# A two-layer graph network on one core: four columns of each router block picked out of a table in SBUF instead of gathered

## The chip, the cores and the metric

The kernel runs on one core of a Trainium2 chip. Its time is the device time of one execution in microseconds (us). Three runs gave 3686.65, 3687.11 and 3687.81 us; the median is 3687.11. The engines are TensorE (PE), VectorE (DVE), ScalarE (ACT), GpSimd (POOL) and SyncE (SP), each with its own instruction stream, in order, held to the others by semaphores alone.

## What is computed

The first layer normalises 6,250 rows of 256, multiplies them with a matrix and sums the results over 200,000 edges. The second is a mixture of four experts, whose router is a graph attention over 131,072 edges and one loop for each node:

```
h     = (x @ W_gat).reshape(M, 4, 4)               # heads, experts
e     = leaky_relu((h*att_src).sum(-1)[src] + (h*att_dst).sum(-1)[dst], 0.2)
ee    = exp(e - segment_max(e, dst)[dst])
alpha = ee / (segment_sum(ee, dst)[dst] + 1e-16)
agg   = segment_sum(h[src] * alpha[..., None], dst) + b_gat
top 2 of mean over heads of layernorm(agg) -> weights w of two experts
out   = x + sum over experts: gate * (gelu(x @ W1 + b1) @ W2 + b2)
```

What an edge needs of its source is one row of 24 numbers: 16 of h, 4 source scores and 4 target scores. The router's table holds these rows for 50 x 128 = 6,400 nodes.

## The kernel before

The first stages (to about 2,180 us) sort the edges and do the first layer; their gathers are line 692. This change touches the last stage but for buffers, so only that is told here.

The router's table is computed at line 1523 into `table`, an SBUF tile of 128 partitions x 50 x 24 (1,200 columns): node 128*b + p lies in partition p, block b. It is also stored to DRAM (`tab_d`). The edges, sorted by target, lie as 128 partitions x 1,073 columns, and column by column each partition needs one table row. GpSimd fetches a column with one indirect DMA, 128 rows of 24 numbers (line 707, in `gather_block`). Columns go in blocks of 30 (`GW`): 36 blocks, the last one of 23. A chunk i holds three blocks (`GG`), and block k uses slot k mod 3 of `edge_ring`; a slot is gathered anew once its sums have been stored (`block_stored`) and VectorE has copied out the next indices (`slot_ready`).

VectorE works a block in `router_block` (lines 1582 to 1630): it waits for the block's gathers (`gat_in`), then does the scores, running maxima by scans, two differences (lines 1614 and 1615), waits for ScalarE's exponential of them (line 902, semaphores `block_expo` and `block_exp`), scales the rows and runs 20 scans (line 1628). SyncE then stores the sums.

Beside it run the experts. An `expert_chunk` covers 512 nodes and 4 experts. For each expert TensorE does the first product in 4 parts (line 1084, banks 0 and 1 in turn, ScalarE's Gelu at line 893 behind each part), then the second product with its bias (lines 1093 and 1094) in banks 2 and 3, then ScalarE copies the result out (line 898). Behind that copy of expert e = 0, 1, 2, in ScalarE's own order, stands the exponential of router block 3(i-1)+e; expert 3 has none. SyncE loads the next chunk's nodes when the last first product is done.

At the end the tails of the 128 partitions are joined, the sums of each node's last edge are gathered (line 724), the gates computed, and the experts' outputs weighted and added.

The functions that the change touches:

## Time and profile before

| | |
|---|---|
| median of three runs | 3687.11 us |
| profiled execution | 3684.18 us |
| its span, first to last instruction | 3682.4 us |
| instructions | 50,262 |
| mean granted TensorE clock | 0.847 |
| router stage | about 2,188 to 3,547 us |
| line 707 (router gathers) | 1,073, 1021.4 us busy |

The profile is of the profiled execution. Its page gives engine shares, the span in 40 slices, the chain that ended last, and groups of instructions. Busy times of different engines overlap; what the time is made of is read from the chain and from who waits for whom. A float32 product of TensorE shows as two records, so 8 records of line 1084 are four products. "PEclk" is the share of TensorE's full clock, 2.4 GHz, that was granted: 1.00 or, at 1.2 GHz, 0.50; a window that holds both gives a number between.

### The profile page before, as it was taken

To read this page: it belongs to the slowest core of one execution; us is meant where nothing else is said; L and a number is where in the kernel's file an instruction comes from. 1 tells how busy PE (TensorE), PEld (TensorE's weight loads), DVE (VectorE), ACT (ScalarE), POOL (GpSimd) and SP (SyncE) were. 2 spreads that over 40 slices of the span, in tenths; PEclk is the share of its full clock that TensorE was granted. 3 is DMA by queue.
4 is the path that set the end of the run, shared out by engine and by line. 5 is a ranking of instruction groups with operands and counts; after the bars stand their busy time and mean duration, and the time that the engine had idled before them with its cause. 6 is when DMAs were issued, how large, how long until landed. Compare 5 with 4: busy or idle time off the path is not lost.

```text
span 3682.4 us, 50262 instructions
## 1 busy us (share of the span) xinstructions
PE 2496.6 (68%) x8581; PEld 1541.0 (42%) x8581; DVE 2058.2 (56%) x5644; ACT 1424.8 (39%) x4241; POOL 2636.3 (72%) x2760
## 2 busy tenths in 40 slices
PE   3777767776767766667666668776557676576746
PEld 2444444454444444444444445443334333343425
DVE  8868788877776777777767653323222222323246
ACT  4357666654444444444444313222122221222214
POOL 3467777777777777777777767777777777777761
PEclk8878999888888888888888868998888888898978
DMA  5134444444444444444444442222212222222236
GB/s 160 45 105 116 116 115 114 115 110 115 116 116 116 116 115 116 116 116 116 115 115 115 125 121 74 50 47 41 45 35 45 46 45 41 40 45 41 50 127 251
DMA packets 183449, 346.81 MB, mean 94 GB/s; under 512 B 50076, under 2 KB 115813, under 8 KB 183248
## 3 DMA queue, kind: packets, MB, share of 16 engines
q0 software_dynamic: 111008, 238.19, 26.9%
q1 hardware_dynamic: 70976, 105.23, 8.0%
q8 instruction: 78, 1.28, 0.1%
q14 instruction: 123, 1.01, 0.1%
q10 hardware_dynamic: 1264, 1.11, 0.1%
HBM read 284.17 MB, written 60.17 MB: 94 GB/s over the span
## 4 chain that ended last, share of the span: by engine, by line
POOL 39%; DMA 23%; issue 18%; DVE 7%; PE 7%; SPq 4%; ACT 1%; DVEq 0%; POOLq 0%; ACTq 0%
POOL big L707 28%; DMA gathered<-h_d,big 22%; POOL gathered L692 10%; PE ps L1046 4%; SPq L540 4%; POOL big L724 1%; DVE big L1469 1%; PE ps L967 1%; ACT junk L768 1%; DVE big L1158 1%; DVE big L1159 1%; DVE big L1198 1%; PE ps L989 0%; DVE big L1188 0%; DVE big L1742 0%
## 5 line engine op out<-in xcount | busy, mean ns | idle before, releaser
L692 POOL DMA_INDIRECT gathered<-h_d,big x1564 | 1485.3, 950 | 493.3 <-issue 279.4
L1046 PE MATMUL ps<-gathered,mid 128*128 x3512 | 1275.5, 499 | 572.3 <-SPq L537 336.5
L707 POOL DMA_INDIRECT big<-tab_d,big x1073 | 1021.4, 952 | 327.0 <-issue 327.0
L1046 PEld LDWEIGHTS ps<-gathered,mid 128*128 128x128 f32 x3512 | 723.5, 228 | 942.2 <-issue 813.1
L1084 PE MATMUL ps<-late,weights 128*128 128x512 f32 (+1 forms) x832 | 411.0, 645 | 390.2 <-ACT gathered L893 383.4
L1469 DVE TENSOR_TENSOR big<-big,ps 128x280 f32 x878 | 387.7, 442 | 373.0 <-PE ps L1046 357.8
L757 ACT ACTIVATE ps<-big 128x576 f32<-128x576 f32 (+3 forms) x342 | 222.2, 650 | 668.7 <-DVEq L1509 606.4
L1598 DVE COPY big<-flags 128x30 int32 x33 | 6.4, 192 | 797.0 <-DMA big<-tab_d,big 797.0
L1446 DVE SCALAR_TENSOR_TENSOR mid<-ps,big,step_rows 128x256 f32<-128x256 f32 x878 | 415.1, 473 | 37.9 <-DVE big L1159 22.8
L1084 PEld LDWEIGHTS ps<-late,weights 128*128 128x128 f32 x832 | 166.9, 216 | 610.5 <-ACT gathered L893 413.8
L1093 PE MATMUL ps<-weights,gathered 128*128 128x256 f32 x1568 | 391.1, 392 | 39.1 <-ACT gathered L893 39.1
L849 ACT ACTIVATE oh_lo<-digit_axis,big 128x128 bf16<-128x128 f32 x1024 | 395.4, 386 | 0.0
L848 ACT ACTIVATE oh_hi<-digit_axis,big 128x64 bf16<-128x64 f32 x1024 | 341.1, 333 | 31.9 <-PE ps L1052 31.8
L1093 PEld LDWEIGHTS ps<-weights,gathered 128*128 128x128 f32 x1568 | 282.3, 190 | 158.2 <-ACT gathered L893 80.3
L1455 DVE BATCH_NORM_STATS2 big<-big x580 | 247.8, 427 | 103.4 <-DVE big L1159 32.0
L1158 DVE TENSOR_TENSOR big<-big,ps 128x576 f32<-128x576 f32 (+3 forms) x342 | 249.8, 730 | 12.7 <-ACT ps L757 12.0
L1159 DVE TENSOR_TENSOR big<-big,ps 128x576 f32<-128x576 f32 (+3 forms) x342 | 249.6, 730 | 0.0
L898 ACT ACTIVATE mid<-ps 128x1024 f32<-128x1024 f32 (+1 forms) x52 | 50.6, 974 | 510.0 <-PE ps L1094 510.0
L893 ACT ACTIVATE gathered<-ps,b1s 128x512 f32<-128x512 f32 (+1 forms) x208 | 133.9, 661 | 196.5 <-PE ps L1084 195.6
L843 ACT ACTIVATE step_rows<-big 128x2 f32 x878 | 165.3, 190 | 68.6 <-DVE mid L1446 43.5
L1052 PE MATMUL ps<-oh_hi,oh_lo 128*128 128x64 bf16 x1024 | 171.5, 205 | 0.0
L1052 PEld LDWEIGHTS ps<-oh_hi,oh_lo 128*128 128x128 bf16 x1024 | 112.2, 110 | 93.3 <-issue 11.9
(307 smaller groups left out, 1935.6 us busy)
## 6 DMA issues: line engine op xcount, KB each, us to landing
gathered<-h_d,big POOLq DMA_INDIRECT x1564, 2.8
y_d<-mid SPq DMA_DIRECT2D x48, 512.0 KB, 2.8
big<-tab_d,big POOLq DMA_INDIRECT x1073, 2.4
sums_d<-big SPq DMA_DIRECT2D x35, 360.0 KB, 2.3
weights<-y_d SPq DMA_DIRECT2D x12, 1024.0 KB, 9.5
h_d<-gathered SPq DMA_DIRECT2D x25, 280.0 KB, 2.2
xT_d<-gathered SPq DMA_DIRECT2D x25, 256.0 KB
big<-in_x SPq DMA_DIRECT2D x3, 2048.0 KB, 10.2
```

The source lines that it names most:

```text
L692: nc.gpsimd.indirect_dma_start(gathered[:, n % RING, t, :], None, h_d[:, :], bass.IndirectOffsetOnAxis(ap=tile_cols[c][:, at:at + 1], axis ...
L707: nc.gpsimd.indirect_dma_start(edge_ring[:, g, q, :], None, tab_d[:, :], bass.IndirectOffsetOnAxis(ap=gat_slot[:, g, q:q + 1], axis=0)).th ...
L848: nc.scalar.activation(oh_hi[:, q % HQ, :], digit_axis[:, 0:64], ACT.Sign, bias=dig_hi[:, q:q + 1])
L849: nc.scalar.activation(oh_lo[:, q % HQ, :], digit_axis[:, :], ACT.Sign, bias=dig_lo[:, q:q + 1]).then_inc(digit_ready, 1)
L1046: last = nc.tensor.matmul(ps_step[k % PRING], onehot[:, k % RING, t, :], flat[:, bass.ds(slot + t * DX, DX)], start=(t == 0), stop=(t == W ...
L1052: nc.tensor.matmul(ps_hist, oh_lo[:, q % HQ, :], oh_hi[:, q % HQ, :], start=False, stop=False).then_inc(digit_done, 1)
L1084: last = nc.tensor.matmul(bank(f % 2)[:, 0:T], w1s[:, e, k, f * P:(f + 1) * P], xc[:, 0:tiles, k * P:(k + 1) * P], start=(k == 0), stop=(k ...
L1093: nc.tensor.matmul(y, hidden[:, e % 2, f, n * P:(n + 1) * P], w2s[:, e, f, :], start=(f == 0), stop=False)
L1158: V.tensor_tensor(tlo, lo, hi, ALU.min)
L1159: last = V.tensor_tensor(thi, lo, hi, ALU.max)
L1446: V.scalar_tensor_tensor(out=onehot[:, k % RING, :, :], in0=ps_iota.unsqueeze(1).to_broadcast([P, WIN, P]), scalar=block_base[:, k:k + 1], ...
L1469: V.tensor_tensor(nodes[:, bass.ds(col, DX)], nodes[:, bass.ds(col, DX)], ps_step[k % PRING], ALU.add).then_inc(step_added, 1)
```

## The change

Of each block from 1 to 34 only 26 columns are gathered; the last 4 (`PICKS`) are picked out of `table` in SBUF. The node's index is split into its low digit (the partition) and its high digit (which of the 50 blocks). While it works block k, VectorE prepares block k+1: it compares the low digits with 0..127 to four one-hot tiles (`low_hot`), TensorE transposes them into bank 7, ScalarE copies them to `low_hot_t`, and TensorE multiplies each with the whole table (three products, 512 + 512 + 176 columns) into `ps_pick`. VectorE multiplies that product with a mask of the high digit and sums over the 50 blocks, which leaves the wanted row, and copies the four rows into the block's last columns at the start of the next block. Block 0 is gathered whole, the last block too.

The places in the streams: VectorE's one-hot tiles stand ahead of its wait for the block's gathers, the masks and sums behind the block's last copy. On TensorE the transposes stand between an expert's first and second product; pick 0 behind the second product; picks 1 to 3 behind the next expert's first product, for the third block of a chunk behind the first product of the next chunk's expert 0. Pick m waits until the sum of pick m-1 is done (`rows_chosen`). On ScalarE the copy of the turned tiles stands ahead of the copy of the expert's output. `oh_hi`, `oh_lo` and `junk` of the first stages, the mask's products and the picked rows share a new buffer `scratch`; the digits lie in `stats`. The diff, without the loops' new bounds for buffers and semaphores:

```diff
     BLOCK_WAITS = 9
+    PICKS = 4
+    PREPS = GG * NCH - 2
...
-        junk = sb("junk", [P, RAW_W[1]], BF16)
+        scratch = sb("scratch", [P, 64 * HQ // 2 + P * HQ // 2 + (RAW_W[1] + 1) // 2])
+        oh_hi = scratch[:, 0:64 * HQ // 2].bitcast(BF16).rearrange("p (q c) -> p q c", q=HQ)
+        oh_lo = scratch[:, 64 * HQ // 2:(64 + P) * HQ // 2].bitcast(BF16).rearrange("p (q c) -> p q c", q=HQ)
+        junk = scratch[:, (64 + P) * HQ // 2:].bitcast(BF16)[:, 0:RAW_W[1]]
+        products = scratch[:, 0:NBP * ROW].rearrange("p (n f) -> p n f", f=ROW)
+        picked_rows = scratch[:, NBP * ROW:NBP * ROW + PICKS * ROW].rearrange("p (m f) -> p m f", f=ROW)
...
+        low_hot = step_iota[:, 0:PICKS * P].rearrange("p (m c) -> p m c", m=PICKS)
+        low_hot_t = step_iota[:, PICKS * P:2 * PICKS * P].rearrange("p (m c) -> p m c", m=PICKS)
...
+        pick_at = stats[:, :, :].rearrange("p n s -> p (n s)")
+        LISTED = GG * NCH - 1
+        low_of = pick_at[:, 0:LISTED * PICKS]
+        high_of = pick_at[:, LISTED * PICKS:2 * LISTED * PICKS]
+        listed = lambda a: a[:, 0:LISTED * GW].rearrange("p (b q) -> p b q", q=GW)[:, :, GW - PICKS:GW]
+        ps_pick = ps[:, 4 * 512:4 * 512 + NBP * ROW]
...
-                gather_block(0, g, GW, True)
+                gather_block(0, g, GW - PICKS if g else GW, True)
             with pool.Fori(1, NCH - 1) as i:
                 for g in range(GG):
-                    gather_block(i, g, GW, False)
+                    gather_block(i, g, GW - PICKS, False)
             for g in range(GG):
-                gather_block(NCH - 1, g, block_width(NCH - 1, g), False)
+                gather_block(NCH - 1, g, GW - PICKS if g < GG - 1 else LAST_W, False)
...
+                    if e in picks:
+                        act.wait_ge(low_turned, (i - 1) * GG + e + 1)
+                        nc.scalar.activation(low_hot_t, bank(7)[:, 0:PICKS * P].rearrange("p (m c) -> p m c", m=PICKS),
+                                             ACT.Copy).then_inc(low_copied, 1)
...
-                expert_chunk(i, CHT, False, True)
+            with act.Fori(1, NCH) as i:
+                expert_chunk(i, CHT, False, True, range(GG))
+            expert_chunk(NCH, CHT, False, True, range(1))
...
+            def pick(j, m):
+                pe.wait_ge(rows_chosen, j * PICKS + m + 1)
+                flat_table = table.rearrange("p n f -> p (n f)")
+                for a in range(0, NBP * ROW, 512):
+                    b = min(a + 512, NBP * ROW)
+                    last = nc.tensor.matmul(ps_pick[:, a:b], low_hot_t[:, m, :], flat_table[:, a:b], start=True, stop=True)
+                last.then_inc(rows_picked, 1)
+
+            def expert_chunk(i, tiles, first, picks=(), rest=()):
...
                         last.then_inc(up_done, 1)
+                    j = (i - 1) * GG + e
+                    if e in rest:
+                        for m in range(1, PICKS):
+                            pick(j - 1, m)
+                    if e in picks:
+                        pe.wait_ge(low_ready, j + 1)
+                        for m in range(PICKS):
+                            last = nc.tensor.transpose(bank(7)[:, m * P:(m + 1) * P], low_hot[:, m, :], ident[:, :])
+                        last.then_inc(low_turned, 1)
                     pe.wait_ge(act_done, (i * EXP + e + 1) * FC)
                     if not (first and e == 0):
                         pe.wait_ge(y_copied, i * EXP + e)
@@ -1093,10 +1130,15 @@
                             nc.tensor.matmul(y, hidden[:, e % 2, f, n * P:(n + 1) * P], w2s[:, e, f, :], start=(f == 0), stop=False)
                         last = nc.tensor.matmul(y, ones[0:1, :], b2s[0:1, e, :], start=False, stop=True)
                     last.then_inc(down_done, 1)
+                    if e in picks:
+                        pe.wait_ge(low_copied, j + 1)
+                        pick(j, 0)
 
             expert_chunk(0, REST, True)
-            with pe.Fori(1, NCH + 1) as i:
-                expert_chunk(i, CHT, False)
+            expert_chunk(1, CHT, False, range(GG), range(1, GG))
+            with pe.Fori(2, NCH) as i:
+                expert_chunk(i, CHT, False, range(GG), range(GG))
+            expert_chunk(NCH, CHT, False, range(1), range(2))
...
+                    if low.shape[1] > 1:
+                        for where, index in ((low_of, low), (high_of, at)):
+                            done(V.tensor_copy(where.rearrange("p (b m) -> p b m", m=PICKS), listed(index)))
...
-            def router_block(i, g, more, width=GW):
+            def router_block(i, g, more, width=GW, picked=True, prepares=True):
                 k = i * GG + g
                 over_heads = lambda a: a.unsqueeze(2).to_broadcast([P, width, HEADS])
                 first, reset, going = b_first[:, 0:width], b_reset[:, 0:width], b_in[:, 0:width]
@@ -1593,7 +1638,14 @@
                     dve.wait_ge(block_steps, k * BLOCK_WAITS + waits[0])
 
                 rows = edge_ring[:, g, 0:width, :]
-                dve.wait_ge(gat_in[g], i * (16 * GW) + 16 * width)
+                if prepares:
+                    for m in range(PICKS):
+                        last = V.tensor_scalar(low_hot[:, m, :], iota_c[:, :], low_of[:, bass.ds((k + 1) * PICKS + m, 1)], None, ALU.is_equal)
+                    last.then_inc(low_ready, 1)
+                dve.wait_ge(gat_in[g], i * (16 * (GW - PICKS)) + 16 * (width - PICKS if picked and g else width))
+                if picked:
+                    dve.wait_ge(rows_chosen, k * PICKS + 1)
+                    V.tensor_copy(rows[:, GW - PICKS:GW, :], picked_rows)
                 if more:
                     V.tensor_copy(gat_slot[:, g, :], edge_idx[:, bass.ds((k + GG) * GW, GW)]).then_inc(slot_ready, 1)
                 V.tensor_copy(first, starts[:, bass.ds(k * GW, width)])
@@ -1629,14 +1681,28 @@
                 after(last)
                 V.tensor_copy(carry_sum, rows[:, width - 1, 0:NS]).then_inc(block_summed, 1)
                 assert waits[0] == BLOCK_WAITS
+                if prepares:
+                    for m in range(PICKS):
+                        at = k * PICKS + m
+                        dve.wait_ge(rows_picked, at + 1)
+                        dve.wait_ge(rows_chosen, at + 1)
+                        V.scalar_tensor_tensor(out=products, in0=iota_c[:, 0:NBP].unsqueeze(2).to_broadcast([P, NBP, ROW]),
+                                               scalar=high_of[:, bass.ds((k + 1) * PICKS + m, 1)],
+                                               in1=ps_pick.rearrange("p (n f) -> p n f", f=ROW),
+                                               op0=ALU.is_equal, op1=ALU.mult).then_inc(rows_masked, 1)
+                        dve.wait_ge(rows_masked, at + 1)
+                        V.tensor_reduce(picked_rows[:, m, :], products.rearrange("p n f -> p f n"), axis=AX.X, op=ALU.add).then_inc(rows_chosen, 1)
 
             dve.wait_ge(table_stored, 16)
-            with dve.Fori(0, NCH - 1) as i:
+            dve.sem_inc(rows_chosen, 1)
+            for g in range(GG):
+                router_block(0, g, True, GW, g > 0)
+            with dve.Fori(1, NCH - 1) as i:
                 for g in range(GG):
                     router_block(i, g, True)
 
             for g in range(GG):
-                router_block(NCH - 1, g, False, block_width(NCH - 1, g))
+                router_block(NCH - 1, g, False, block_width(NCH - 1, g), g < GG - 1, g == 0)
 
 
             dve.wait_ge(block_summed, GG * NCH)
```

## Rows read from the trace of the kernel before

**Rows 1.** The page, parts 1 and 5: busy us (share) xcount; idle before, releaser.

```profile
PE 2496.6 (68%) x8581; PEld 1541.0 (42%) x8581; DVE 2058.2 (56%) x5644; ACT 1424.8 (39%) x4241; POOL 2636.3 (72%) x2760
...
L1093 PEld LDWEIGHTS ps<-weights,gathered 128*128 128x128 f32 x1568 | 282.3, 190 | 158.2 <-ACT gathered L893 80.3
```

**Rows 2.** The chain of waits from 2180 us on, its shares by line.

```profile
by line: POOL big L707 67.4%; issue 23.6%; POOL big L724 3.0%; DVE big L1742 1.0%; DMA gathered<-y_d 0.9%; PE ps L1123 0.4%; DMA big<-sums_d,end_idx 0.4%; DVE big L1628 0.2%; DVE big L1749 0.2%; DMA big<-tab_d,big 0.2%; DMA sums_d<-big 0.1%
```

**Rows 3.** Line 707: count, ns min/median/max, first and last start.

```profile
L707 POOL DMA_INDIRECT big<-tab_d,big x1073: 940/944/1374, 2187.9 to 3535.1; - x179
```

**Rows 4.** VectorE in order of time, one router block: start, us, instruction [idle before].

```profile
2604.30 0.18 DVE L1598 COPY big<-flags 128x30 int32 x1 [25.58 <-DMA big<-tab_d,big]
...
2608.99 0.22 DVE L1617 COPY big<-big 128x120 f32<-128x120 f32 x1 [0.47 <-ACT big L902]
...
2614.61 0.18 DVE L1630 COPY big<-big 128x20 f32<-128x20 f32 x1
...
2642.08 0.18 DVE L1598 COPY big<-flags 128x30 int32 x1 [27.29 <-DMA big<-tab_d,big]
```

**Rows 5.** VectorE in order of time, ahead of the first router block.

```profile
2223.58 0.28 DVE L1569 TENSOR_SCALAR big<-iota_c,head_node 128x128 f32<-128x128 f32 x1
```

**Rows 6.** TensorE in order of time, in the first stage, behind pauses.

```profile
74.10 1.11 PE L991 MATMUL ps<-ident,big 128*128 128x128 f32 x4 [3.97 <-DVEq L1211]
...
75.86 2.23 PE L967 MATMUL ps<-gathered 128*128 128x304 f32 x4
...
117.67 0.66 PE L991 MATMUL ps<-ident,big 128*128 128x128 f32 x4 [2.87 <-DVEq L1211]
...
118.59 1.19 PE L967 MATMUL ps<-gathered 128*128 128x304 f32 x4
```

**Rows 7.** TensorE in order of time, beside the router blocks.

```profile
2617.20 1.99 PE L1093 MATMUL ps<-weights,gathered 128*128 128x256 f32 x8 [0.78 <-ACT gathered L893]
...
2627.39 3.70 PE L1084 MATMUL ps<-late,weights 128*128 128x512 f32 x8
...
2648.80 5.29 PE L1084 MATMUL ps<-late,weights 128*128 128x512 f32 x8 [17.71 <-ACT gathered L893]
...
2665.06 7.13 PE L1084 MATMUL ps<-late,weights 128*128 128x512 f32 x16
```

**Rows 8.** VectorE's lines by form: out<-in xcount | busy us, mean ns | idle.

```profile
L1158 DVE TENSOR_TENSOR big<-big,ps 128x576 f32<-128x576 f32 x210 | 157.2, 749 | 2.6 <-ACT ps L757 1.9
...
L1660 DVE SCALAR_TENSOR_TENSOR big<-iota_c,head_node,big 128x1225 f32<-128x1225 f32 x1 | 1.5, 1496 | 0.0
...
L1719 DVE TENSOR_REDUCE big<-big 128x132 f32<-128x528 f32 x1 | 1.0, 1048 | 0.0
...
L1708 DVE TENSOR_REDUCE big<-big 128x33 f32<-128x528 f32 x1 | 0.7, 706 | 0.0
...
L1719 DVE TENSOR_REDUCE big<-big 128x64 f32<-128x256 f32 x1 | 0.6, 587 | 0.0
...
L1708 DVE TENSOR_REDUCE big<-big 128x16 f32<-128x256 f32 x1 | 0.4, 421 | 0.0
```

**Rows 9.** ScalarE in order of time, at block 0 and at a later block.

```profile
2271.66 0.40 ACT L902 ACTIVATE big<-big 128x240 f32<-128x240 f32 x1
...
2627.58 1.02 ACT L898 ACTIVATE mid<-ps 128x1024 f32<-128x1024 f32 x1 [10.43 <-PE ps L1094]
...
2628.62 1.28 ACT L902 ACT_TABLE_LOAD   x1
...
2646.34 0.40 ACT L902 ACTIVATE big<-big 128x240 f32<-128x240 f32 x1 [16.44 <-DVE big L1615]
```

**Rows 10.** VectorE in order of time, the end of the last block.

```profile
3546.59 0.18 DVE L1630 COPY big<-big 128x20 f32<-128x20 f32 x1
```

**Rows 11.** Two windows: us, busy PE, PEld, DVE, ACT, POOL; PEclk; DMA share; GB/s.

```profile
2648.80:2651.00 2.20, 2.20 (x3) 1.17 (x4) 2.20 (x12) 0.53 (x1) 1.70 (x2) 0.50 0.13 9
2665.00:2683.00 18.00, 17.22 (x57) 9.89 (x56) 2.88 (x14) 3.77 (x5) 13.73 (x15) 1.00 0.20 39
```

More of the change, by code:

```diff
@@ L232, in gnn_ffn_kernel @@
         onehot = mid[:, :].rearrange("p (r t c) -> p r t c", r=RING, t=WIN)
-        junk = sb("junk", [P, RAW_W[1]], BF16)
+        scratch = sb("scratch", [P, 64 * HQ // 2 + P * HQ // 2 + (RAW_W[1] + 1) // 2])
[4 more added lines that the diff above has]
+        picked_rows = scratch[:, NBP * ROW:NBP * ROW + PICKS * ROW].rearrange("p (m f) -> p m f", f=ROW)
         yst = mid[:, :].rearrange("p (s n c) -> p s n c", s=2, n=CHT)
-        step_iota = sb("step_iota", [P, C_STEPS[1]])
+        step_iota = sb("step_iota", [P, max(C_STEPS[1], 2 * PICKS * P, 4 * P)])
+        low_hot = step_iota[:, 0:PICKS * P].rearrange("p (m c) -> p m c", m=PICKS)
+        low_hot_t = step_iota[:, PICKS * P:2 * PICKS * P].rearrange("p (m c) -> p m c", m=PICKS)
         xn = flat[:, 0:4 * D].rearrange("p (u c) -> p u c", u=2)
@@ L254, in gnn_ffn_kernel @@
         zero_bf = sb("zero_bf", [P, P], BF16)
-        oh_hi = sb("oh_hi", [P, HQ, 64], BF16)
-        oh_lo = sb("oh_lo", [P, HQ, P], BF16)
         digit_axis = sb("digit_axis", [P, P])
@@ L351, in gnn_ffn_kernel @@
         gat_in = [s(f"gat_in{g}") for g in range(GG)]
+        low_ready, low_turned, low_copied = s("low_ready"), s("low_turned"), s("low_copied")
+        rows_picked, rows_masked, rows_chosen = s("rows_picked"), s("rows_masked"), s("rows_chosen")
         xc_in, up_done, act_done, down_done, y_copied = (s("xc_in"), s("up_done"), s("act_done"),
@@ L649, in _ @@
                            allow_small_or_imprecise_dtypes=True).then_inc(consts, 1)
-            nc.gpsimd.iota(step_iota[:, :], [[1, C_STEPS[1]]], base=0, channel_multiplier=0,
+            nc.gpsimd.iota(step_iota[:, 0:C_STEPS[1]], [[1, C_STEPS[1]]], base=0, channel_multiplier=0,
                            allow_small_or_imprecise_dtypes=True).then_inc(consts, 1)
@@ L885, in _, with expert_chunk @@
             copy_xT2(UNITS - 1, 0, False)
-            def expert_chunk(i, tiles, first, blocks):
+            def expert_chunk(i, tiles, first, blocks, picks=()):
                 for e in range(EXP):
@@ L904, in _ @@
             expert_chunk(0, REST, True, False)
-            with act.Fori(1, NCH + 1) as i:
-                expert_chunk(i, CHT, False, True)
+            with act.Fori(1, NCH) as i:
+                expert_chunk(i, CHT, False, True, range(GG))
+            expert_chunk(NCH, CHT, False, True, range(1))
             act.wait_ge(run_expo, 1)
@@ L1074, in _ @@
             turn_x(UNITS - 1, 0, xn2_ready, xn2_turned, False, xT2_ready)
-            def expert_chunk(i, tiles, first):
+            def pick(j, m):
[6 more added lines that the diff above has]
+            def expert_chunk(i, tiles, first, picks=(), rest=()):
                 T = tiles * P
```

## The prediction, made before the changed kernel was run

> **What bounds the kernel now.** I read the page's list of engine shares first [rows 1]: GpSimd leads with 72%, but no engine is near full, so the share alone names no bound. The chain of waits over the router stage does [rows 2]: of the last 1,502 us, 67% are line 707's gathers and 24% "issue", the short pause that follows each of them. The gathers' own rows [rows 3] show 1,073 of them, starting from 2187.9 to 3535.1, and behind each a pause of 0.3 us that nothing explains: (3535.1 − 2187.9) / 1,072 = 1.257 us from one to the next, without a gap over a ring that is three blocks deep. So a block of 30 columns costs 30 × 1.257 = 37.7 us, and two neighbouring blocks on VectorE [rows 4] do lie 37.8 us apart, 10.5 us of it work and 27.3 us waiting for gathers to land. That wait is the room in which the change puts its work. In the same room TensorE and ScalarE run one expert for each block, and a fourth between every third block and the next.
>
> **What is removed.** Blocks 1 to 34 lose 4 gathers each, 136 in all. At 1.257 us that is 171 us of GpSimd time; 26 gathers take 32.7 us. If gathers still set the pace, all of it is won.
>
> **What is added.** For each of these 34 blocks VectorE makes four one-hot rows, TensorE turns them, ScalarE copies them out (512 columns, beside the expert's second product), and then four times TensorE multiplies one against the whole 1,200-column table, VectorE masks the product by the high digit and reduces it to one row of 24. The prices, each from the nearest row:
> - One-hot rows: line 1569 is the same operation on 128 columns and took 0.28 us [rows 5]: four of them, overlapping a little, take 1.0 us with the hand-over.
> - Turning: four 128x128 transposes took 0.66 us at full clock [rows 6]; with a hand-over of 0.05 and a first weight load of 0.19 [rows 1], 0.9 us.
> - One product: four 128x512 products took 3.70 us [rows 7], 1.8 ns a column, so 1,200 columns 2.17 us; with the weight load and hand-overs 2.5 us.
> - The mask: 1,225 elements with the same repeated first operand took 1.50 us [rows 8], so 1.47 us. The new one reads PSUM; line 1158, which does so too, took 0.75 us for 576 elements, no more for each, so I keep the value.
> - The reduction of 1,200 elements, read with a step of 24: contiguous reductions took 0.421 us for 256 elements and 0.706 for 528, so 1.05 ns an element on a base of 0.15 us. Reductions that read with a step took 0.587 and 1.048 for the same sizes (line 1719; lines 1715 and 1720 lie within 4% of it): 1.70 ns an element [rows 8]. The change reads with a step, so 0.15 + 1,200 × 1.70 ns = 2.2 us; bounds 1.41 us, at the contiguous rate, and 2.3 us.
>
> The page "VectorE: DVE Perf Modes" of the Trainium skill (perf-mode tier table) gives a reduction the plain rate, one element per cycle, whatever it reads. By it the estimate is 1.4 us instead of 2.2; the contiguous rows agree, the stepped rows do not, so I go by the stepped rows and keep the rule as a rival.
>
> VectorE's extra work is then 1.0 + 0.2 (copying the rows in) + 4 × 3.75 (mask, reduction, two hand-overs) = 16 us a block. On top of 10.5 us that would fit into 32.7. What decides is the order in which the engines must do it.
>
> **The order.** The product buffer is one, so product m+1 waits for reduction m: a round is 2.5 + 3.75 = 6.25 us. TensorE issues products 1 to 3 of a block inside the *next* expert, after its first product and ahead of its second; so that expert's second product cannot start until VectorE has finished the picks. Behind it are queued that expert's transposes (waiting for VectorE's next one-hot rows), ScalarE's copy of its output, and, behind that on ScalarE, the exponential that VectorE needs in the next block. In the kernel before all this was done some 16 us ahead: ScalarE loaded its table and sat waiting for VectorE [rows 9]. After the change it is in series. From the moment VectorE starts a block (0.0), gathers long landed:
>
> 1.0 one-hot rows; 1.9 transposes; the second product takes 10.2 us (2617.20 to 2627.39 [rows 7]), and ScalarE starts its copy at 12.3; copy 1.02, table load 1.28, exponential 0.40 with their small gaps [rows 9]: 15.0. VectorE's work behind the exponential is 5.8 us (2608.99 to 2614.79 [rows 4]): 20.8. First mask and reduction (their product was done at 14.4): 24.6. TensorE meanwhile did the next expert's first product, to 21.7, so it is ready: three rounds, 43.3 us. The 4.2 us of router work in front of the exponential hide beside the second product.
>
> Behind every third block, TensorE has expert 3 to do before it reaches products 1 to 3: first product to 21.8, 0.8 us for ScalarE, second product to 32.7, and the next expert's first product of 7.13 us [rows 7]: 39.85. VectorE idles from 24.6. Three rounds: 58.6 us.
>
> So three blocks take 2 × 43.3 + 58.6 = 145 us, where the gathers ask for 3 × 32.7 = 98 and took 113 before. GpSimd falls idle; the stage gets a new bound, a loop through VectorE, TensorE and ScalarE.
>
> **The sum.** Block 0's exponential waits for the first chunk's expert 0 as before (done at 2272.1 [rows 9]), now 0.9 us later: VectorE's work behind it to 2278.7, picks 3.75 + 3 × 6.25: 2301.3. Blocks 1 to 33 are followed by picks, 11 of them of the third kind: 22 × 43.3 + 11 × 58.6 = 1,597 us, to 3898.5. Block 34 has no picks but TensorE's delayed second product (16.0 us), block 35 a whole expert between the two exponentials (19.0 us): 3933.5, where before the last copy ended at 3546.8 [rows 10]. What follows hangs on the same events and keeps its 3682.4 − 3546.8 = 135.6 us: 4069 us of span.
>
> **The clock.** These are durations at 2.4 GHz, granted share 1.00 while experts run on end [rows 11]. After TensorE's long pauses the share is 0.50 [rows 11], 1.2 GHz, and four products take 5.3 us instead of 3.70 [rows 7]: 1.7 us. The new pauses are 3 to 5 us. Early in the kernel nine groups of four transposes follow pauses of 2.4 to 4.3 us; seven began at the low level (1.1 us, as behind 3.97), two kept the high one (0.66, as behind 2.87) [rows 6]. At the low level a product costs 1.9 us more (304-column products 2.23 against 1.19 [rows 6]). Places in a block behind such a pause: rounds 2 and 3 and the start of the next transposes, 1.9 + 1.9 + 1.7 = 5.5 us; seven ninths of it 4.3 us; 33 blocks, 142 us. Bounds: none, and all of it with round 1 too, 5.5 × 33 + 1.9 × 22 = 223 us.
>
> Span 4069 + 142 = 4211. The profiled execution took 3684.18 us for a span of 3682.4, and the median of the runs shown is 3687.1, 4.7 above the span: 4,215 us, 14% slower.
>
> At nothing I count the two copies of index digits in the first stage (VectorE, under 1 us beside line 692's gathers), the moved buffers, and the one-hot copy on ScalarE (0.6 us, with 9 us until the second product ends). If that cover went, it would add 34 × 0.6 = 20 us.
>
> **Rivals.**
> - *The gathers still set the pace* (faster): each block then takes 32.7 us, and 136 × 1.257 = 171 us go: 3,516 us. For it: VectorE's 27 us fit the block. Against it: it holds only if the path of 43 us falls below 32.7, so if TensorE's second product ran ahead of the picks; by the code it stands behind them. No change at all would need an average of 37.7 us where I have 48.4 and more. Chances 6% and 2%.
> - *The reduction streams one element per cycle*: 0.78 us less for each pick on the path, four in the first kind and three in the third (the first is done while VectorE waits): 22 × 3.1 + 11 × 2.3 + 3 = 97 us, so 4,118 us. 18%. For it the contiguous rows, against it all the stepped ones.
> - *The clock stays up in the picks*: 4,073 us; with the rival above 3,976. For it the two groups that kept it, and 40% busy in the picks; against it the other seven. 14%.
> - *Expert 3 doesn't stand in the way*, as its work fits where TensorE waits: every block takes 43.3 us, 11 × 15.3 = 168 us less, 4,047 us. Against it TensorE's order. 5%.
>
> **How the numbers follow.** My forecast 55%, its own range 4,150 to 4,300. The range that takes in the three slower rivals, two together at the low end and all clock losses at the high end (4,215 + 81, and 2.3 us reductions: 4,310), is 3,970 to 4,310; left out are the fast side (8%) and about 10% of surprises. 0.2%, about 7 us, is what a measurement can tell from no change. Faster 6%, same 2%, slower 92%.
>
> **What would show it.** In the changed profile GpSimd's share falls to near 60% and line 707 leaves the chain; VectorE's wait for gathers is gone and in its place it waits for TensorE's products and ScalarE's exponential; VectorE's block starts lie about 43 to 49 us apart twice and 59 to 64 us the third time; reductions show 2.2 us, masks 1.47; products follow each other at 6.3 us, or 8 where the clock is low. I am wrong if VectorE's blocks still begin with a long wait for the gathers, or if ScalarE's exponential comes within a few us of line 1615 as before.

## The result and the profile after

The changed kernel takes 4428.44 us (median of four runs, 4425.82 to 4430.85) against 3687.46 for the kernel before (four runs, 3686.65 to 3688.94): a ratio of 1.201, 95% interval 1.199 to 1.203. It is slower, as forecast, but by 741 us, where 528 were predicted; 4,428 lies 118 us above the top of the range. The profiled execution has a span of 4428.9 us.

The page after the change, parts 1, 2 and 5 (columns as in [rows 1], the second line the granted clock in 40 slices):

```profile
PE 3040.5 (69%) x9533; PEld 1818.8 (41%) x9533; DVE 2691.4 (61%) x6088; ACT 1448.8 (33%) x4275; POOL 2498.0 (56%) x2624
...
PEclk9888988988888888888777778777777787777787
...
L722 POOL DMA_INDIRECT big<-tab_d,big x937 | 885.6, 945 | 1116.6 <-issue 761.7
...
L1101 PE MATMUL ps<-late,step_iota 128*128 128x512 f32 (+1 forms) x816 | 489.0, 758 | 415.8 <-DVE scratch L1694 415.8
...
L1689 DVE SCALAR_TENSOR_TENSOR scratch<-iota_c,stats,ps 128x1200 f32<-128x1200 f32 x136 | 199.1, 1464 | 583.5 <-PE ps L1101 582.7
...
L1694 DVE TENSOR_REDUCE scratch<-scratch 128x24 f32<-128x1200 f32 x136 | 412.7, 3035 | 4.6
...
L1669 DVE COPY big<-big 128x120 f32<-128x120 f32 (+1 forms) x36 | 8.1, 224 | 486.2 <-ACT big L921 486.2
```

GpSimd has fallen from 72% to 56%, and line 722 (line 707 before [rows 3]) has 1,117 us of gaps. The mask costs the 1.47 us that were forecast; the reduction costs 3.04 us, not 2.2. VectorE's long waits are now 583 us for the products (line 1101) and 486 us for the exponential (line 921). The chain of waits from 2180 us to the end, where 67.4% were gathers [rows 2]:

```profile
by line: PE ps L1130 20.1%; PE ps L1101 19.4%; DVE scratch L1694 12.7%; DVE scratch L1689 8.1%; PE ps L1112 7.8%; issue 6.8%; PE ps L1131 5.8%; DVE big L1680 4.3%; POOL big L739 2.0%; PE ps L1122 1.6%; ACT L921 1.4%; DMA xT_d<-gathered 1.1%
```

No gather of the router is left in it. It is made of the experts' second products (lines 1130 and 1131), the column products, that is the products of a turned one-hot tile with the table (line 1101), the reductions and the masks. VectorE in order of time, the marks of one block of the third kind and of the two that follow (compare [rows 4]):

```profile
2716.47 0.87 DVE L1643 TENSOR_SCALAR step_iota<-iota_c,stats 128x128 f32<-128x128 f32 x4
...
2735.12 0.22 DVE L1669 COPY big<-big 128x120 f32<-128x120 f32 x1 [13.61 <-ACT big L921]
...
2740.88 1.46 DVE L1689 SCALAR_TENSOR_TENSOR scratch<-iota_c,stats,ps 128x1200 f32<-128x1200 f32 x1
...
2761.59 1.46 DVE L1689 SCALAR_TENSOR_TENSOR scratch<-iota_c,stats,ps 128x1200 f32<-128x1200 f32 x1 [16.17 <-PE ps L1101]
...
2770.69 1.46 DVE L1689 SCALAR_TENSOR_TENSOR scratch<-iota_c,stats,ps 128x1200 f32<-128x1200 f32 x1 [4.57 <-PE ps L1101]
...
2784.24 0.86 DVE L1643 TENSOR_SCALAR step_iota<-iota_c,stats 128x128 f32<-128x128 f32 x4
...
2840.36 0.87 DVE L1643 TENSOR_SCALAR step_iota<-iota_c,stats 128x128 f32<-128x128 f32 x4
...
2893.96 0.86 DVE L1643 TENSOR_SCALAR step_iota<-iota_c,stats 128x128 f32<-128x128 f32 x4
```

The blocks take 67.8, 56.1 and 53.6 us; the sum had 58.6 and twice 43.3, before the clock's share, and 59 to 64 and twice 43 to 49 with it. Rounds are 9.1 us (2761.59 to 2770.69), not 6.3, nor the 8 forecast for a low clock. TensorE in the same block (compare [rows 7]):

```profile
2717.39 1.12 PE L1122 MATMUL ps<-ident,step_iota 128*128 128x128 f32 x4 [5.52 <-DVE step_iota L1643]
2718.30 3.62 PE L1130 MATMUL ps<-weights,gathered 128*128 128x256 f32 x8
...
2723.00 3.51 PE L1130 MATMUL ps<-weights,gathered 128*128 128x256 f32 x8
...
2727.07 1.99 PE L1130 MATMUL ps<-weights,gathered 128*128 128x256 f32 x8
...
2732.16 2.28 PE L1101 MATMUL ps<-late,step_iota 128*128 128x512 f32 x6
...
2759.26 2.18 PE L1101 MATMUL ps<-late,step_iota 128*128 128x512 f32 x6
2766.18 4.37 PE L1101 MATMUL ps<-late,step_iota 128*128 128x512 f32 x6 [4.74 <-DVE scratch L1694]
2775.28 4.37 PE L1101 MATMUL ps<-late,step_iota 128*128 128x512 f32 x6 [4.73 <-DVE scratch L1694]
```

The same product takes 2.2 us straight behind other work and 4.37 behind a pause of 4.7. Behind a pause of 5.5 us the transposes and the first two of the second product's four tiles are slow too (3.62 and 3.51 us against 1.99), so that this product takes 13.9 us instead of 10.2; in every third block only the first tile is. Windows over the slow start, over a column product behind other work and over one behind a pause show the level (columns as in [rows 11], PEclk third from the end):

```profile
2717.40:2726.50 9.10, 9.10 (x23) 6.34 (x23) 3.87 (x19) 0.60 (x1) 2.44 (x3) 0.52 0.06 5
2759.30:2761.40 2.10, 2.10 (x7) 0.91 (x5) 0.00 (x0) 0.69 (x1) 1.77 (x2) 1.00 0.13 12
2766.20:2770.50 4.30, 4.30 (x6) 1.82 (x6) 0.00 (x0) 0.00 (x0) 3.08 (x5) 0.50 0.10 9
```

The slow start and the slow product ran at the clock's low level, 1.2 GHz (0.52 and 0.50 granted), the fast product at the high level, 2.4 GHz (1.00).

### The profile page after: what moved, and what is told of

It reads as the page before. It is cut to its first block, busy times and chain, and to the rows that moved or that the text cites. A ratio compares the mean times of both kernels' runs of the same rounds, so it can differ in the third digit from the quotient of the medians.

```text
span 4428.9 us, 53010 instructions
## 1 busy us (share of the span) xinstructions
PE 3040.5 (69%) x9533; PEld 1818.8 (41%) x9533; DVE 2691.4 (61%) x6088; ACT 1448.8 (33%) x4275; POOL 2498.0 (56%) x2624
## 4 chain that ended last, share of the span: by engine, by line
PE 32%; DMA 21%; DVE 20%; issue 10%; POOL 10%; SPq 3%; ACT 3%; DVEq 1%; ACTq 0%; POOLq 0%
DMA gathered<-h_d,big 19%; PE ps L1130 10%; PE ps L1101 10%; POOL gathered L707 9%; DVE scratch L1694 6%; DVE scratch L1689 4%; PE ps L1112 4%; SPq L555 3%; PE ps L1131 3%; PE ps L1066 2%; DVE big L1680 2%; POOL big L739 1%; ACT scratch L783 1%; PE ps L987 1%; PE ps L1122 1%
## 5 line engine op out<-in xcount | busy, mean ns | idle before, releaser
L722 POOL DMA_INDIRECT big<-tab_d,big x937 | 885.6, 945 | 1116.6 <-issue 761.7
L1101 PE MATMUL ps<-late,step_iota 128*128 128x512 f32 (+1 forms) x816 | 489.0, 758 | 415.8 <-DVE scratch L1694 415.8
L1689 DVE SCALAR_TENSOR_TENSOR scratch<-iota_c,stats,ps 128x1200 f32<-128x1200 f32 x136 | 199.1, 1464 | 583.5 <-PE ps L1101 582.7
L1101 PEld LDWEIGHTS ps<-late,step_iota 128*128 128x128 f32 x816 | 213.1, 278 | 706.8 <-DVE scratch L1694 461.5
L1130 PE MATMUL ps<-weights,gathered 128*128 128x256 f32 x1568 | 479.6, 459 | 12.3 <-ACT gathered L908 12.3
L1694 DVE TENSOR_REDUCE scratch<-scratch 128x24 f32<-128x1200 f32 x136 | 412.7, 3035 | 4.6
L1130 PEld LDWEIGHTS ps<-weights,gathered 128*128 128x128 f32 x1568 | 343.1, 230 | 130.3 <-issue 54.8
L864 ACT ACTIVATE scratch<-digit_axis,big 128x128 bf16<-128x128 f32 x1024 | 395.3, 386 | 0.0
L1112 PE MATMUL ps<-late,weights 128*128 128x512 f32 (+1 forms) x832 | 350.1, 574 | 9.0 <-DMA late<-xT_d 6.6
L863 ACT ACTIVATE scratch<-digit_axis,big 128x64 bf16<-128x64 f32 x1024 | 341.0, 333 | 32.7 <-PE ps L1072 32.2
```

Of the source, the lines that this page charges most:

```text
L722: nc.gpsimd.indirect_dma_start(edge_ring[:, g, q, :], None, tab_d[:, :], bass.IndirectOffsetOnAxis(ap=gat_slot[:, g, q:q + 1], axis=0)).th ...
L863: nc.scalar.activation(oh_hi[:, q % HQ, :], digit_axis[:, 0:64], ACT.Sign, bias=dig_hi[:, q:q + 1])
L864: nc.scalar.activation(oh_lo[:, q % HQ, :], digit_axis[:, :], ACT.Sign, bias=dig_lo[:, q:q + 1]).then_inc(digit_ready, 1)
L1101: last = nc.tensor.matmul(ps_pick[:, a:b], low_hot_t[:, m, :], flat_table[:, a:b], start=True, stop=True)
L1112: last = nc.tensor.matmul(bank(f % 2)[:, 0:T], w1s[:, e, k, f * P:(f + 1) * P], xc[:, 0:tiles, k * P:(k + 1) * P], start=(k == 0), stop=(k ...
L1130: nc.tensor.matmul(y, hidden[:, e % 2, f, n * P:(n + 1) * P], w2s[:, e, f, :], start=(f == 0), stop=False)
```

## The experiments

The theory after the first trace: the order of the engines is as forecast, and the miss is two sizes, the reduction and the clock. The rival to each part is told in the expectations. Each edit is against the changed kernel unless it says otherwise. The runs e1 to e7 are single executions, those named with c are medians of four. Runs of the kernel before beside them gave 3692.36 us (one, beside e1, e2, e3 and e6), 3685.12 (median of seven, beside e4, e7, c2 and c3r) and 3686.49 (median of seven, beside e5 and c4r): 10 us between all of them, where no difference from the changed kernel that is read below is under 190 us.

### The reduction without its step: e1_contig

VectorE turns the table once, so that a column's 50 nodes lie beside each other.

```diff
-        products = scratch[:, 0:NBP * ROW].rearrange("p (n f) -> p n f", f=ROW)
+        products = scratch[:, 0:NBP * ROW].rearrange("p (f n) -> p f n", n=NBP)
...
+            done(V.tensor_copy(products, table.rearrange("p n f -> p f n")))
+            done(V.tensor_copy(table.rearrange("p n f -> p (n f)"), scratch[:, 0:NBP * ROW]))
...
-  V.tensor_reduce(picked_rows[:, m, :], products.rearrange("p n f -> p f n"), ...
+  V.tensor_reduce(picked_rows[:, m, :], products, ...
```

> The table is turned once, so that the 50 blocks of one feature lie side by side; mask and reduction then read without a step. Theory: the reduction of 1,200 elements takes 3.03 us in the changed kernel because it reads with a step of 24 numbers; read in order it takes 1.41 us (line 1708's 1.05 ns an element on a base of 0.15). The loop gets 4 x 1.6 us shorter behind blocks of the first two kinds and 3 x 1.6 us behind those of the third: 22 x 6.5 + 11 x 4.9 + 6 = 203 us, so about 4,225 us. Rival: it is slow because the mask has only just written what it reads, or because of the work beside it; then it stays near 3.0 us and the time near 4,428.

Measured: 4196.97 us. VectorE's lines by form:

```profile
L1689 DVE SCALAR_TENSOR_TENSOR scratch<-iota_c,stats,ps 128x1200 f32<-128x1200 f32 x136 | 199.1, 1464 | 568.6 <-PE ps L1101 567.7
L1694 DVE TENSOR_REDUCE scratch<-scratch 128x24 f32<-128x1200 f32 x136 | 190.8, 1403 | 4.6
```

The step cost 3.035 − 1.403 = 1.63 us a reduction, and its removal gave 231 us: 125 reductions on the path (22 × 4 + 11 × 3 + 4) make 204. TensorE's pauses became shorter with it, but most of the products behind them stayed at 3.7 to 4.4 us. The rival, a wait for what the mask has just written, falls: the mask still writes it just before.

### TensorE kept busy while it waits: e2_warm

Filler products of 512 columns, whose output nobody reads, ahead of each wait for a reduction or for the one-hot rows.

```diff
+            def keep_busy(count):
+                for _ in range(count):
+                    nc.tensor.matmul(bank(7), ident[:, :], table.rearrange("p n f -> p (n f)")[:, 0:512], start=True, stop=True)
...
                         for m in range(1, PICKS):
+                            if m > 1 or e:
+                                keep_busy(3)
                             pick(j - 1, m)
+                        if e in picks:
+                            keep_busy(4)
```

> TensorE does three further products of 512 columns (into bank 7, read by nobody) ahead of each wait for a reduction, and four ahead of its wait for the one-hot rows. Theory: the products cost 4.37 us instead of 2.2, and the second product 13.9 us instead of 10.2, because TensorE's clock falls in the pauses; with the pauses filled it stays at the high level, and a block loses 3 x 2.1 + 3.6 = 10 us: 33 x 10 = 330 us, about 4,100 us. Rival: the low level has another reason; then the further products take 1.8 us each, three of them outlast the pause of 4.7 us by 0.7, and the time rises by some 60 us to 4,490.

Measured: 4194.15 us: 234 less, but not the 330 expected: the fillers end some 2 us before the wait does, and in part of the blocks the second product still began low. The mean granted clock rose from 0.810 to 0.892. TensorE in order of time:

```profile
2730.49 0.66 PE L1130 MATMUL ps<-ident,step_iota 128*128 128x128 f32 x4 [2.09 <-DVE step_iota L1651]
2730.98 2.90 PE L1138 MATMUL ps<-weights,gathered 128*128 128x256 f32 x8
...
2757.66 2.28 PE L1101 MATMUL ps<-late,step_iota 128*128 128x512 f32 x6 [1.58 <-DVE scratch L1702]
...
2764.69 3.26 PE L1101 MATMUL ps<-late,step_iota 128*128 128x512 f32 x6 [2.17 <-DVE scratch L1702]
```

The products are at 2.28 us behind a gap of 1.6 us, one is slower behind 2.2, and the first tile of the second product shown here still takes 2.90. The fillers delay no product, since a rest of the wait stands behind them.

### Both at once: e7_both

The two edits together.

> The changed kernel with both of the things that the prediction mis-sized taken away at once: the table lies with a column's nodes beside each other (mask and reduction read without a step) and TensorE multiplies filler columns while it waits. If the two misses are the whole of it, and the order of the work is as forecast, the time is what the prediction's own sum gives for a full clock and a reduction of 1.40 us: 4069 - 125 x 0.8 = 3969, plus some 25 for the fillers that stand ahead of a product and the rounds in which the clock is still low: 3,970 to 4,040 us. The rival: the two overlap (a short pause does not let the clock fall, so that the fillers bring nothing more than the short reduction brought): 4,150 to 4,197 us.

Measured: 3937.64 us (span 3935.6), some 30 below the expected range. The prediction's own sum with the full clock and a reduction of 1.40 us gives a span of 3,969, 33 more: it has 40.1 us for a block of the first two kinds and 56.2 for the third, and they took 39.2 and 54.5. The granted clock was 1.00 from 2,310 to 3,720 us, where the changed kernel had 0.76 from 2,188 to 4,330. TensorE's groups here (busy us, mean ns | idle before):

```profile
L1138 PE MATMUL ps<-weights,gathered 128*128 128x256 f32 x1568 | 387.9, 390 | 12.3 <-ACT gathered L908 12.3
...
L1101 PE MATMUL ps<-late,step_iota 128*128 128x512 f32 (+1 forms) x816 | 309.2, 515 | 35.3 <-DVE scratch L1702 35.3
...
L1139 PE MATMUL ps<-b2s,ones 1*128 1x256 f32 x392 | 136.0, 426 | 0.0
...
L1130 PE MATMUL ps<-ident,step_iota 128*128 128x128 f32 x136 | 22.2, 286 | 15.0 <-DVE step_iota L1651 15.0
```

The groups of the changed kernel that answer to the first, third and fourth of them:

```profile
L1130 PE MATMUL ps<-weights,gathered 128*128 128x256 f32 x1568 | 479.6, 459 | 12.3 <-ACT gathered L908 12.3
...
L1131 PE MATMUL ps<-b2s,ones 1*128 1x256 f32 x392 | 147.5, 458 | 0.0
...
L1122 PE MATMUL ps<-ident,step_iota 128*128 128x128 f32 x136 | 37.4, 430 | 181.9 <-DVE step_iota L1643 181.9
```

The same counts, so the differences are the clock: 489.0 − 309.2 = 180 us in the column products, (479.6 + 147.5) − (387.9 + 136.0) = 103 in the second products, 15 in the transposes, 298 in all. A low product costs 4.37 − 2.28 = 2.09 us more, so some 86 of the 136 were low. The products that follow a pause number 22 × 3 + 11 × 2 = 88, and in the changed kernel's trace each of them took over 3 us.

### The order undone: e3_inter

The same instructions in another order: pick 1 alone stays ahead of the second product, pick 2 stands in its middle, pick 3 and the transposes behind it, and on ScalarE the copy of the turned one-hot rows stands behind the output copy.

```diff
                     if e in rest:
-                        for m in range(1, PICKS):
-                            pick(j - 1, m)
-                    if e in picks:        # transposes
-                        ...
+                        pick(j - 1, 1)
...
+                        if n == 1 and e in rest and PICKS > 2:
+                            pick(j - 1, 2)
                     last.then_inc(down_done, 1)
+                    if e in rest:
+                        for m in range(3, PICKS):
+                            pick(j - 1, m)
+                    if e in picks:        # transposes
+                        ...
```

> Same instructions, another order on TensorE and ScalarE: an expert's second product comes between the picks (pick 1 ahead of it, pick 2 in its middle, pick 3 and the transposes behind it), and ScalarE copies the turned one-hot rows behind the expert's output. Theory: the stage is bound by the order, the second product standing behind all picks. Then the exponential is ready when VectorE wants it and the masks hide the second product: from a block's start 5.4 us to the exponential, 0.5 for it, 5.8 behind it, four times 4.55 for mask and reduction and three products of 2.5 us between: 38 us a block, about 53 for the third, and about 3,860 us in all. Rival: VectorE's own work (some 30 us a block) and the clock set the pace and the order nothing: within 50 us of 4,428.

Measured: 3881.44 us, 547 less. VectorE in order of time:

```profile
2730.56 1.02 DVE L1646 TENSOR_SCALAR step_iota<-iota_c,stats 128x128 f32<-128x128 f32 x4
...
2735.94 0.22 DVE L1672 COPY big<-big 128x120 f32<-128x120 f32 x1 [0.47 <-ACT big L921]
...
2764.55 1.47 DVE L1692 SCALAR_TENSOR_TENSOR scratch<-iota_c,stats,ps 128x1200 f32<-128x1200 f32 x1 [18.32 <-PE ps L1101]
...
2783.22 0.86 DVE L1646 TENSOR_SCALAR step_iota<-iota_c,stats 128x128 f32<-128x128 f32 x4
...
2819.92 0.86 DVE L1646 TENSOR_SCALAR step_iota<-iota_c,stats 128x128 f32<-128x128 f32 x4
...
2856.68 1.01 DVE L1646 TENSOR_SCALAR step_iota<-iota_c,stats 128x128 f32<-128x128 f32 x4
```

The wait for the exponential is 0.47 us again, as it was before the change [rows 4]; two blocks take 36.7 us, and the third kind 52.7, 18.3 of it behind expert 3. The reduction is still 3.0 us here: three quarters of the loss hang on the order, which also lets the clock rise, as the second product fills TensorE's pauses. Of the 547 us some 195 are the clock (the busy times of TensorE's groups are that much shorter); pick 0, behind the transposes and their pause of 5.5 us, still takes up to 4.36 us. What the moves on TensorE and the one on ScalarE are worth by themselves was not run. The Trainium skill's page "TensorE: Matmul & The Clock Gate" (section "Loop structure matters more than you think") says that it is the loop nest that keeps products warm, by having them follow each other without waits. The traces agree: 4.37 us behind pauses in the changed kernel, 2.28 here for the products set between tiles, with a mean granted clock of 0.860 against 0.810.

### One link of the loop: e5_expfirst

ScalarE's exponential ahead of the same expert's output copy instead of behind it; three lines moved.

> The changed kernel with one thing moved: ScalarE takes a block's exponential before the output copy of the same expert instead of behind it. The theory (the exponential's place is a part of the loop): in the trace of the changed kernel the first mask of a block starts at 2740.88, 6.5 us behind the end of its product (2732.16 + 2.28), because VectorE got the exponential at 2735.1; taken earlier, the first reduction ends some 6 us sooner, the product of column 1 then waits for the first product of the next expert alone (until 2741.3 instead of 2745.4) and has no pause ahead of it, so that it runs at the full clock: 4.1 + 2.1 us for each of 22 blocks of the first two kinds, the third kind still waits for expert 3: 4,290 to 4,340 us. The rival (the second product that stands between the transposes and column 0 sets the loop alone, and the exponential hides beside it): 4,420 to 4,435 us.

Measured: 4234.8 us: 194 less, beyond the expected 90 to 140. Three blocks take 160.5 us (2624.28 to 2784.71), 17 less than 177.5. VectorE in order of time:

```profile
2677.20 0.22 DVE L1669 COPY big<-big 128x120 f32<-128x120 f32 x1 [0.47 <-ACT big L916]
...
2688.40 1.46 DVE L1689 SCALAR_TENSOR_TENSOR scratch<-iota_c,stats,ps 128x1200 f32<-128x1200 f32 x1 [5.47 <-PE ps L1101]
```

TensorE in order of time, the start of a second product:

```profile
2739.57 3.57 PE L1130 MATMUL ps<-weights,gathered 128*128 128x256 f32 x8
...
2743.70 2.00 PE L1130 MATMUL ps<-weights,gathered 128*128 128x256 f32 x8
```

The first mask now waits for its product, not for the exponential, so that link was in the loop. About half of the gain is clock: the column products are busy for 434 us instead of 489, the second products for 586 instead of 627. Only the first tile of a second product is low (3.57, then 2.00), where the changed kernel had two in two blocks of three. Why it rises sooner here, behind a pause of the same 5.5 us, isn't settled.

### Two columns: e4_two

```diff
-    PICKS = 4
+    PICKS = 2
```

> The changed kernel with two columns picked on chip instead of four, all else as it is. GpSimd keeps 28 gathers a block, 28 x 1.257 = 35.2 us. The theory (the loop through TensorE's order and ScalarE binds, with rounds of 7 to 9 us): a block of the first two kinds loses two rounds against the 54 to 56 us measured, so 35 to 38 us, and the third kind, which waits some 16 us for expert 3, 47 to 58 us; three blocks 115 to 125 us against 113 before: 3,700 to 3,810 us. The rival (GpSimd's gathers set the pace again as soon as the loop is shorter than they are): 35.2 us a block, 3,605 us.

Measured: 3775.43 us; three blocks take 119.5 us (2530.74 to 2650.25), against 3 × 37.7 before [rows 3]. The gathers that are left would need 3 × 35.2 = 105.6 us. So the loop binds with two columns too, in the third kind of block (49.3 us); the other two kinds, at 34.8 and 35.4 us, are at about the gathers' pace.

### What a step costs: e6_probe

Against the kernel before: six reductions ahead of the first router block, with outputs that nobody uses. They read 1,056 to 1,200 elements: sums over 50 without a step, with a step of 24 and of 25; over 300 with a step of 4; over 4 with a step of 24 and of 132.

> The kernel before, and six reductions one after the other on VectorE ahead of its first router block, where it waits over 40 us for ScalarE; time unchanged within 10 us of 3,687. Sums over 50: read in order, read with a step of 24 numbers, with a step of 25; sums over 300 with a step of 4; sums over 4 with a step of 24 and of 132. Theory (the price is the step, and grows with the length of the sum): 1.4 us in order, 3.0 us with 24 and with 25, near 3 us also for the sums over 300, 2.0 us for both sums over 4 (1.70 ns an element, as line 1719). Rival 1 (24 is a special step): 25 comes to 2.2 us or less. Rival 2 (the buffer just written or the neighbours, not the step): all 50-sums take the same.

Measured: 3688.98 us, no change to the kernel. VectorE by form, in that order (the first row is the first two together, 1403 and 3037 ns):

```profile
L1650 DVE TENSOR_REDUCE big<-late 128x24 f32<-128x1200 f32 x2 | 4.4, 2220 | 0.1
...
L1650 DVE TENSOR_REDUCE big<-flags 128x24 f32<-128x1200 f32 x1 | 2.4, 2399 | 0.0
...
L1650 DVE TENSOR_REDUCE big<-late 128x4 f32<-128x1200 f32 x1 | 2.3, 2300 | 0.0
L1650 DVE TENSOR_REDUCE big<-late 128x288 f32<-128x1152 f32 x1 | 2.1, 2124 | 0.0
...
L1650 DVE TENSOR_REDUCE big<-late 128x264 f32<-128x1056 f32 x1 | 2.0, 1967 | 0.0
```

On the prediction's base of 0.15 us that is 1.04 ns an element without a step, 2.41 with a step of 24 and sums over 50, but 1.87 with 25, 1.79 with 4, and 1.71 to 1.72 for sums over 4. The prediction's 1.70 came from sums over 4 [rows 8]; it is right for those and 0.7 ns short for this one. The expectation missed in part: it had 3.0 us for step 25 and for the sums over 300, which took 2.40 and 2.30, and its rival for step 25 (2.2 or less) wasn't met either. At the same step of 24, 50 terms cost more than 4. No single price for "a step" covers these rows. Why 24 and 25 differ isn't settled: the read with step 25 was also from another tile (`flags` instead of the table), which no run takes apart. The Trainium skill's page "Advanced Engine Details and Errata" (section "Memory Cachelines") says that SBUF is read in lines of 16 bytes and that accesses which each go to another line are slower. The runs agree in the sign: all five stepped reads, of 16 bytes and more, took 1.6 to 2.3 times as long for an element as the contiguous one.

### Versions meant to be faster: c3r, c2, c4r

All three have the turned table of e1_contig and the order of e3_inter; c3r picks three columns and c4r four, both with the third block's picks in expert 3 instead of the next chunk's expert 0; c2 picks two.

> A version meant to beat both: three columns on chip, the table with a column's nodes beside each other, the second product of an expert between the picks, the low copy and the exponential behind the output copy on ScalarE, and the third block's picks 1 and 2 in expert 3 instead of in the next chunk's expert 0. Loop by the same prices: 29 to 39 us a block, so the gathers bind, 27 x 1.257 = 33.9 us against 37.7: 33 x 3.77 = 124 us less, 3,560 to 3,575 us. The rival: TensorE's own work, which comes to 33 to 35 us a block with the picks in it (each second block with an expert more), sets the pace at a clock that falls in the pauses: 36 to 38 us a block, 3,620 to 3,690 us.

Measured: 3553.79 us (four runs), ratio to the kernel before 0.964, interval 0.962 to 0.966: it beats both kernels, and lies 6 us below the expected range. GpSimd's gathers in the list of its groups:

```profile
L722 POOL DMA_INDIRECT big<-tab_d,big x971 | 924.2, 952 | 295.9 <-issue 295.6 <-DMA sums_d<-big 0.3
```

The chain of waits from 2180 us to the end, its shares by line:

```profile
by line: POOL big L722 66.6%; issue 23.5%; POOL big L739 3.3%; DVE big L1812 1.1%; DMA gathered<-y_d 0.9%; PE ps L1167 0.4%; DMA big<-sums_d,end_idx 0.4%; DVE big L1682 0.3%; DVE big L1819 0.2%; DMA big<-tab_d,big 0.2%; DMA sums_d<-big 0.2%
```

The gathers are without a gap and lead the chain again, with about the share that they had before the change [rows 2], and 102 of them are gone: 102 × 1.257 = 128 us, of 131 measured.

> Two columns on chip, the table with a column's nodes beside each other, the second product between the picks, the low copy and the exponential behind the output copy. The loop is 27 to 34 us a block, the third kind up to 42, so the gathers bind with 28 x 1.257 = 35.2 us against 37.7: 33 x 2.5 = 83 us less, 3,600 to 3,615 us. The rival: the third block of a chunk still waits for expert 3 and cannot be made up by the other two: 3,640 to 3,690 us.

Measured: 3601.73 us, ratio 0.978 (0.976 to 0.979): 68 gathers less, 85 us by the same price and 83 measured. Beside e4_two it shows what the order and the layout are worth with the same two columns: 174 us.

> The same version as c3r with four columns instead of three: the table with a column's nodes beside each other, second product between the picks, low copy and exponential behind the output copy, the third block's picks in expert 3. Without a wait GpSimd would need 26 x 1.25 = 32.5 us a block against 33.8. The theory (a column costs a round of 7.1 us in the loop, and the loop of three columns was already near the gathers' pace): the loop grows to 33.5 us for two kinds and 40 to 51 for the third, 107 to 118 us per three blocks: 3,610 to 3,740 us, slower than three columns. The rival (the loop has room for it, and the gathers still bind): 3,510 to 3,525 us.

Measured: 3723.67 us, ratio 1.009 (1.008 to 1.011). The gathers have gaps again, in the list of groups:

```profile
L722 POOL DMA_INDIRECT big<-tab_d,big x937 | 892.5, 952 | 434.6 <-issue 314.4 <-DMA sums_d<-big 119.6 <-DVE big L1652 0.6
```

With the fourth column the loop is longer than the gathers again, even with the order and the reduction mended: three blocks take about 113.5 us, and their 78 gathers would need 98. The version is 1% slower than the kernel before.

## Why the prediction was wrong

Its direction and its mechanism held; two terms of the sum did not, the price of the reduction and the cost of the clock.

- *GpSimd gives back its gathers and no longer binds.* Held: line 722 left the chain, 56% where near 60% was said.
- *The order makes a loop.* Held: VectorE waits for products and the exponential; e3_inter, which moves instructions and changes none, took 547 us off. The exponential's part in it: e5_expfirst, 194 us, about half of them clock. Expert 3 ahead of every third block: VectorE waits 16.2 us where the working has 17.7 (24.6 to 39.85, and 2.5 for the product). The rival that it doesn't stand in the way fell.
- *One-hot rows, mask, product at full clock, VectorE's work behind the exponential.* Held: 0.87, 1.46 and 2.28 us, and 2735.12 to 2740.88, 5.8 us. Without the two terms that failed, the sum came out 33 us too high (e7_both).
- *The reduction, 2.2 us.* Failed: 3.035, above the upper bound of 2.3. The step was seen, its price was carried over from sums over 4 to sums over 50. Worth 0.835 × 125 = 104 us. The Trainium skill's page "VectorE: DVE Perf Modes" (perf-mode tier table) gives a reduction the plain rate, one element per cycle. The runs agree for the contiguous read (1.403 us in e1_contig, where the prediction worked out 1.4 by that rule) and not for this one.
- *The clock, 142 us, at most 223.* Failed: 298 us (e7_both). Two counts were off. All products behind a pause were slow, not seven of nine, and round 1 of the first two kinds, which stood in the upper bound alone, is low as well: the working leaves a pause of 2.9 us ahead of it (21.7 to 24.6), the trace shows 4.2, as the dearer reduction is behind a later exponential. 180 us instead of 1.9 × 2 × 7/9 × 33 = 98; a slow one also cost 2.09 us more, not 1.9. And the second product was charged 1.7 us for its start, from one product behind a single long pause [rows 7], where in two blocks of three two of its four tiles ran low: with the transposes 118 us instead of 1.7 × 7/9 × 33 = 44.

Set together from the forecast span: 4211 − 33 + 104 + (298 − 142) = 4438, against 4428.9 measured. The 33 is itself read from e7_both, so what this tests is that the two terms add up: 204 us for the step and 298 for the clock make 502, and the spans of the two kernels lie 493 us apart. The 9 us left over may be low-clock time off the path; no run tells. The range was too narrow for the same two reasons: its upper end added bounds that were themselves taken from too few rows.

## What to carry to other kernels

When work moves into an engine's idle time, write the loop of hand-overs out first: here 16 us of work in 27 us of idle time cost 741 us, three quarters of it because it stood ahead of what the next block needed; in another order, with three columns and a contiguous reduction, the same idea gave 3.6%. Take a stepped reduction's price from a row with the same step and the same number of terms (at a step of 24, 2.41 ns an element over 50 terms and 1.71 over 4), or lay the data out so that it has none. And price TensorE's low clock over everything that follows a pause, not only over the first product.

## What was not expected of the hardware

A reduction of 1,200 float32 elements took 3.04 us with a step of 24 elements and 2.40 with a step of 25, in another tile. And filler products that compute nothing made the kernel 234 us faster (e2_warm).
